# A macaron block on one core: expert down weights on 128 partitions with block-diagonal last rows, token column by a matmul, fifth group's weights without the token wait

## The chip, the cores and the metric

The kernel runs on 1 core of a Trainium2 chip. The metric is device time in microseconds (us) of one execution; lower is better. The engines named here: TensorE (PE, its weight loads PEld), VectorE (DVE), ScalarE (ACT), GpSimd (POOL) and SyncE (SP, which only issues DMAs). Sixteen DMA engines carry all transfers. GB is 10^9 bytes, KB is 1024 bytes.

## What is computed

A macaron block on x of 2048 tokens by 256 features: `x = x + 0.5*FFN(LN(x))`, then `x = x + attention(LN(x))` (16 heads, segments of 64, linear memory), then again `x = x + 0.5*FFN(LN(x))` with the same FFN weights. The FFN is what the change touches:

```python
logits = x @ gate_w.T                       # 64 experts
topk_w, topk_i = jax.lax.top_k(softmax(logits), 6)
buf[e, slot] = x[token]                     # at most CAP = 32 tokens of an expert
g = einsum('ech,ehi->eci', buf, w_gate)     # 256 -> 176
u = einsum('ech,ehi->eci', buf, w_up)
y = einsum('eci,eih->ech', silu(g) * u, w_down)   # 176 -> 256
out = sum over a token's experts of y * weight, plus a shared SwiGLU of width 352
```

All arithmetic is in float32. The weights of all 64 experts (64 x 3 x 176 x 256 values, 33 MB) are read in each of the two FFNs.

## The kernel before

The program is three blocks one after the other: `ffn(0, acc1)`, `attention()`, `ffn(1, out)`, with a barrier between. Nothing in the attention is touched.

**Routing (first part of an FFN).** DVE takes the statistics of 16 tiles of 128 tokens (`bn_stats`, L100), PE transposes the normalised x (L130) and makes the logits (L353), DVE picks six experts of each token, and from the masks (transposed by PE, L362) the best 32 tokens of each expert by repeated max and match_replace (`best`, L615 to L627). The result is `tokf` (L635): on partition e the 32 token numbers of expert e. Beside this PE makes eight of twelve units of the shared SwiGLU (`shared_unit`, L394) and their down products (`shared_down`, L380); DVE adds those into `x_sb` (`shared_sum`, L564).

**The token column.** The gather needs a token number on each partition: partition p of column g is slot p of group g. POOL stores `tokf` to DRAM (`slot_tok`, L296), waits, loads it back turned round as `tok_col` (L298), loads the whole list on every partition as `tok_row` (L301), and DVE casts `tok_col` to `src_i` (L638). POOL also writes the dispatch table (x and routing weights of each token, 2560 KB, L294), from which it gathers.

**Expert groups.** Four experts of 32 slots make a group of 128 rows; there are 16 groups. SP loads the weights of a group with four DMAs (`load_group`, L254 to L266): gate and up of 704 KB each, onto 128 partitions, and the down weights in two pieces, rows 0 to 95 of each expert on partitions 0 to 95 (384 KB, L263) and rows 96 to 175 on partitions 16 to 95 (320 KB, L265). Rows 0 to 15 of that second half are zeroed once by DVE (L543 for four buffers, L644 and L646 for the two in spare memory), and PE waits for all six (`spare_zero`, L465). There are six weight buffers (RING); groups 0 to 3 are loaded while routing runs. Group 4 lies in the memory of `route` and waits for `gw_ready`, `key_ready` and `tok_loaded` (L270 to L272); group 5 lies in `xw` and waits for the table's write and the second gather (L274); from group 6 on a load waits for the down product of six groups before (L277) and for the landing of the group ahead of it (L256, L262).

PE's loop (L470 to L481) for group c: transposes of gathered tokens of c+2 (`tokensT`), gate and up products of c+1 (`gate_up`, tiles of 32 columns, one expert each), `down(c)`, `dedup(c-1)` (a matmul that sums rows of the same token), `hiddenT(c+1)` (the hidden values turned over, two pieces of 96 rows). ACT does silu and copies out of PSUM (L506, L511, L515, L521), DVE the product (L677), the routing weight (L695) and the lists of equal tokens (L653, L691).

**The scatter.** POOL adds each group's 128 rows into the output in DRAM with an indirect DMA (L327). Every scatter waits until the one before has landed:

```python
if g0 + g > 0:
    pool.wait_ge(scattered, 16 * (g0 + g))
nc.gpsimd.indirect_dma_start(
    out=acc[:, :], out_offset=bass.IndirectOffsetOnAxis(ap=dst_i[:, g:g + 1], axis=0),
    in_=yo[g % 2], in_offset=None, compute_op=ALU.add).then_inc(scattered, 16)
```

Between two scatters POOL issues the gather of a later group (L306, four buffers). The first scatter waits for two DMAs that put `x_sb` into the output (L320, `acc_init`), which stand behind the fifth gather on POOL's queue.

## Time and profile before

| | us |
|---|---|
| median of 3 runs | 1317.9 (1313.64 to 1322.56) |
| the profiled execution | 1321.36 |
| its span, first to last instruction | 1319.5 |
| first FFN, from the span's start; its last scatter is issued at 204.2 | 0 to about 208 |
| second FFN | 1104 to the end |

The profile is one execution on the chip. The span is the time between the first and the last instruction; the execution's own time is 1.9 us more. The stage windows give, for a stretch of time, how long each engine was busy, the granted TensorE clock (PEclk, 1.00 is 2.4 GHz, 0.50 is 1.2 GHz), the mean busy share of the 16 DMA engines (packets overlap, so it can pass 1) and what they moved. In a timeline, [x <-Y] is the engine's idle time ahead of the row and what ended it.

### The profile page before, as it was taken

The page shows a single profiled execution, that of the slowest core. Times are in us where ns is not written, and L with a number is a line of the kernel's source. Part 1 is how long each engine was busy: PE and PEld are TensorE (multiplying, and loading weights), DVE is VectorE, ACT ScalarE, POOL GpSimd, SP SyncE. Part 2 cuts the span into 40 slices and gives each one's busy share as a digit, 9 for nine tenths or more (in the row PEclk, how much of TensorE's full clock was granted, in tenths as well). Part 3 has the DMA queues.
Part 4 walks back from the last instruction along what each step waited for, and adds up shares of the span by engine and source line. Part 5 has one row for each costly group of instructions (what it writes and reads, how often), then busy time and mean ns, then how long its engine had stood idle before and what let it go on. Part 6 is the DMA issues. An engine that isn't in the chain of part 4 may idle for free. (4 is left out here: it accounts for less than half of the span.)

```text
span 1319.5 us, 25581 instructions
## 1 busy us (share of the span) xinstructions
PE 1133.3 (86%) x9364; PEld 918.6 (70%) x9364; DVE 790.3 (60%) x2320; ACT 572.7 (43%) x1560; POOL 489.6 (37%) x656
## 2 busy tenths in 40 slices
PE   5977760799999999999999999999999972987861
PEld 4544530678888888888888888888888761644630
DVE  6742313767777777777677777777777626743310
ACT  3111111656655555555555555555555521211110
POOL 0123321244545444453544545354444510022322
PEclk9988885899999999999999999999999985988976
DMA  9899955200000000000000000000000207979983
GB/s 291 237 285 274 285 113 137 66 17 11 7 22 5 17 22 5 17 20 3 21 17 6 21 12 11 22 5 17 22 5 1 69 4 219 274 203 309 284 182 51
DMA packets 101035, 118.50 MB, mean 90 GB/s; under 512 B 5664, under 2 KB 96816, under 8 KB 100656
## 3 DMA queue, kind: packets, MB, share of 16 engines
q1 hardware_dynamic: 91024, 94.81, 26.1%
q0 software_dynamic: 9888, 22.06, 6.7%
q8 instruction: 76, 1.25, 0.4%
q14 instruction: 47, 0.39, 0.1%
HBM read 98.99 MB, written 17.86 MB: 89 GB/s over the span
## 5 line engine op out<-in xcount | busy, mean ns | idle before, releaser
L875 POOL TENSOR_TENSOR addend<-vraw,nb_head 64x512 f32<-64x512 f32 x126 | 160.8, 1276 | 180.8 <-ACT vraw L1165 175.9
L1179 ACT COPY mem<-bank 128x258 f32<-128x258 f32 x240 | 89.9, 375 | 303.8 <-PE bank L1052 281.4
L1042 PE MATMUL bank<-mem,sg_kq 128*128 128x129 f32 x1024 | 166.1, 284 | 4.6 <-ACT mem L1179 4.6
L1351 DVE SCALAR_TENSOR_TENSOR outs<-bank,rden,addend 128x128 f32<-128x128 f32 x512 | 156.5, 348 | 9.5 <-DVE rden L1346 0.6
L1052 PE MATMUL bank<-outs,pad 128*128 128x129 f32 x960 | 154.9, 284 | 6.1 <-DVE outs L1351 6.0
L901 POOL COPY outs<-outs 64x256 f32<-64x256 f32 x128 | 50.3, 393 | 294.6 <-DVE outs L1351 294.6
L1052 PEld LDWEIGHTS bank<-outs,pad 128*128 128x128 f32 x960 | 136.3, 192 | 24.2 <-issue 8.0
L1042 PEld LDWEIGHTS bank<-mem,sg_kq 128*128 128x128 f32 x1024 | 138.3, 192 | 13.4 <-ACT mem L1179 7.6
L976 PE MATMUL bank<-wv,xnT 128*128 128x128 f32 x1024 | 144.7, 275 | 1.8 <-DVE addend L1334 1.8
L893 POOL TENSOR_TENSOR pad<-neg_sk,own_half 128x256 f32<-128x256 f32 x240 | 142.0, 608 | 4.9
L1073 PE MATMUL bank<-wo,x_sb 128*128 128x256 f32 x512 | 138.6, 382 | 1.3 <-ACT x_sb L1187 1.3
L976 PEld LDWEIGHTS bank<-wv,xnT 128*128 128x128 f32 x1024 | 132.4, 191 | 4.3 <-DVE addend L1334 2.0
L1334 DVE TENSOR_TENSOR addend<-bank,rr 64x256 f32<-64x256 f32 x256 | 107.4, 420 | 35.9 <-PE bank L1022 31.8
L953 PE MATMUL bank<-xnT_hi,wqk_hi 128*128 128x512 f32 x256 | 113.1, 442 | 4.2 <-issue 1.3
L953 PE MATMUL bank<-xnT_hi,wqk_lo 128*128 128x512 f32 x256 | 101.9, 398 | 0.0
L953 PE MATMUL bank<-xnT_lo,wqk_hi 128*128 128x512 f32 x256 | 101.4, 396 | 0.0
L1346 DVE RECIPROCAL rden<-bank 128x2 f32<-128x2 f32 x256 | 43.6, 170 | 80.7 <-PE bank L1042 71.6
L1155 ACT ACTIVATE prob<-qraw,sh 128x64 f32<-128x64 f32 x252 | 84.5, 336 | 11.0 <-DVE sh L1312 4.2
L1073 PEld LDWEIGHTS bank<-wo,x_sb 128*128 128x128 f32 x512 | 84.9, 192 | 6.3 <-issue 1.5
L677 DVE TENSOR_TENSOR hid<-eg,bank 128x176 f32<-128x176 f32 x32 | 10.8, 337 | 121.2 <-ACT eg L511 121.2
L1187 ACT COPY x_sb<-bank 128x256 f32<-128x256 f32 x128 | 77.9, 610 | 0.6 <-PE bank L1064 0.6
L1273 DVE TENSOR_SCALAR prob<-bank 128x512 f32<-128x512 f32 x63 | 43.5, 691 | 49.7 <-PE bank L953 49.7
(190 smaller groups left out, 2053.6 us busy)
## 6 DMA issues: line engine op xcount, KB each, us to landing
wg<-in_w_gate SPq DMA_DIRECT2D x24, 704.0 KB, 5.9
wu<-in_w_up SPq DMA_DIRECT2D x24, 704.0 KB, 8.9
wd<-in_w_down SPq DMA_DIRECT2D x24, 384.0 KB, 7.5
wd<-in_w_down SPq DMA_DIRECT2D x24, 320.0 KB, 9.5
dispatch_table<-xw POOLq DMA_DIRECT2D x2, 2560.0 KB, 11.5
out_x<-x_sb POOLq DMA_DIRECT2D x6, 512.0 KB, 8.3
route<-in_w_gate SPq DMA_DIRECT2D x4, 704.0 KB, 5.3
route<-in_w_up SPq DMA_DIRECT2D x4, 704.0 KB, 8.3
```

What stands on the lines that cost most here:

```text
L875: nc.gpsimd.tensor_tensor(addend[r][rows, t0:t0 + 4, half, :], vraw[rows, :, :], nb_head[r][rows, :].unsqueeze(1).broadcast_to([SEG, 4, DV ...
L893: nc.gpsimd.tensor_tensor(pad[s % PADS][:, :, :], neg_sk[r][:, s // 2:NT:NT // 2, :], own_half[:, s % 2:s % 2 + 1].unsqueeze(2).broadcast_ ...
L953: mm = nc.tensor.matmul(out, a[r][:, w, k, :], b[:, k, cols], start=(n == 0), stop=(n == 3 * KC - 1))
L976: mm = nc.tensor.matmul(vbank[:, t * P:(t + 1) * P], xnT[:, k, tt:tt + P], wv[r][:, k, :], start=(k == 0), stop=(k == KC - 1))
L1042: mm = nc.tensor.matmul(bank[3][:, b * BM:b * BM + MV], sg_kq[r][:, b * (NT // 2) + s // 2, (s % 2) * P:(s % 2 + 1) * P], state[:, b, :], ...
L1052: mm = nc.tensor.matmul(bank[4][:, b * BM:b * BM + MV], pad[s % PADS][:, b, :], outs[s % 4][:, b, :], start=(s == 0 and b == 0), stop=True ...
L1073: mm = nc.tensor.matmul(bank[7][:, 0:D], attT[r][:, c * P:(c + 1) * P], wo[:, c, :], start=(c == 0), stop=(c == ROWG - 1))
L1155: nc.scalar.activation(segs(prob)[:, t, :], segs(smask)[:, t, :], ACT.Exp, bias=sh[:, t:t + 1], scale=SCALE, accum_out=rs[:, t:t + 1]).the ...
L1179: nc.scalar.copy(mem[:, :, :], bank[4][:, :].rearrange("p (b c) -> p b c", c=BM)[:, :, 0:MV]).then_inc(mem_ready, 1)
L1187: nc.scalar.copy(dst[:, :, :, u, :, :], src[:, :, :, 1 - u, :].rearrange("p b m (n c) -> p b m n c", c=ROWG)).then_inc(attT_ready, 1)
L1334: nc.vector.tensor_tensor(addend[r][other, t0 + m:t0 + 4:2, g, :], dot_banks[g][rows, 0:2 * P].rearrange("p (j c) -> p j c", c=P), rr[rows ...
L1351: nc.vector.scalar_tensor_tensor(outs[s % 4][:, b, 0:DV], rd[:, b, 0:DV], rden[:, b:b + 1], addend[r][:, b * (NT // 2) + s // 2, s % 2, :] ...
```

## The change

1. The down weights lie on 128 partitions: rows 0 to 127 of each expert as one matrix (512 KB); rows 128 to 159 of the four experts stacked on 128 partitions (4 x 32, 128 KB); rows 160 to 175 stacked on 64 partitions (4 x 16, 64 KB). That is three DMAs instead of two, of the same bytes. The hidden values' last 48 columns are spread by DVE into two block-diagonal pieces (`tail`: column block e is kept on the rows of expert e, zero elsewhere), PE turns three pieces over, and the down product is four tiles of 32 columns and two full matmuls. The zeroing of the spare rows and the wait for it go.
2. The token column is made on chip: DVE spreads `tokf` (`spread`), one matmul against a constant (`own_group`) ahead of the last early shared unit puts the column into PSUM, and DVE copies it to `src_i` and `tok_col`. The two constants are made by DVE from the identity once, at the start of the first FFN, ahead of the statistics, behind a wait for the constants' load. The load of `tok_row` moves behind the second gather on POOL's queue.
3. Group 4's load no longer waits for the token column.

```diff
 ADD_AT = 12
-HI = 96
-HO = FI - HI
+FT = FI - P
+TA = 32
...
+        own_row, own_group = own_set[:, 0:GE], own_set[:, GE:GE + NG]
         ln_st = sb(top, "ln_st", [P, NT, 6])
...
-                wd = [sb(scope, f"wd{f}{i}", [HI, GE, 2, D]) for i in range(RING - 2)]
+                wd = [sb(scope, f"wd{f}{i}", [P, GE + 2, D]) for i in range(RING - 2)]
...
-                    wd.append(spare[0:HI, 2 * NW:2 * NW + 2 * GE * D].rearrange("p (e j d) -> p e j d", e=GE, j=2))
+                    wd.append(spare[:, 2 * NW:2 * NW + (GE + 2) * D].rearrange("p (e d) -> p e d", d=D))
...
-                hT = [sb(scope, f"hT{f}{i}", [HI, 2, P]) for i in range(2)]
+                tail = [sb(scope, f"tail{f}{i}", [P, GE * FT]) for i in range(2)]
+                hT = [sb(scope, f"hT{f}{i}", [P, 3, P]) for i in range(2)]
...
                         if g >= RING:
-                            sp.wait_ge(wd_loaded[(g - 1) % RING], w_count(g - 1))
-                        nc.sync.dma_start(wd[r][:, :, 0, :], w_down[bass.ds(g * GE, GE), 0:HI, :].rearrange(
-                            "e p d -> p e d")).then_inc(wd_loaded[r], 16)
-                        nc.sync.dma_start(wd[r][HI - HO:HI, :, 1, :], w_down[bass.ds(g * GE, GE), HI:FI, :].rearrange(
-                            "e p d -> p e d")).then_inc(wd_loaded[r], 16)
+                            sp.wait_ge(wd_loaded[(g - 1) % RING], wd_count(g - 1))
+                        experts = slice(g * GE, (g + 1) * GE)
+                        nc.sync.dma_start(wd[r][:, 0:GE, :], w_down[experts, 0:P, :].rearrange("e p d -> p e d")
+                                          ).then_inc(wd_loaded[r], 16)
+                        nc.sync.dma_start(wd[r][:, GE, :], w_down[experts, P:P + TA, :]
+                                          ).then_inc(wd_loaded[r], 16)
+                        nc.sync.dma_start(wd[r][0:GE * TB, GE + 1, :], w_down[experts, P + TA:FI, :]
+                                          ).then_inc(wd_loaded[r], 16)
 
                     for g in range(NG):
                         if g == RING - 2:
                             sp.wait_ge(gw_ready, f + 1)
                             sp.wait_ge(key_ready, 2 * (f + 1))
-                            sp.wait_ge(tok_loaded, 16 * (f + 1))
...
                     pool.wait_ge(tok_ready, f + 1)
                     nc.gpsimd.dma_start(slot_tok.rearrange("o (e c) -> (o e) c", c=CAP), tokf[:, :]).then_inc(tok_stored, 16)
-                    pool.wait_ge(tok_stored, 16 * (f + 1))
-                    nc.gpsimd.dma_start(tok_col[:, :], slot_tok.rearrange("o (g p) -> p (o g)", p=P),
-                                        allow_slow_non_contiguous=True).then_inc(tok_loaded, 16)
-                    pool.wait_ge(zero_done, 16)
-                    nc.gpsimd.dma_start(tok_row[:, :], slot_tok.broadcast_to([P, E * CAP])).then_inc(row_loaded, 16)
-                    pool.wait_ge(src_ready, f + 1)
+                    pool.wait_ge(src_ready, 2 * (f + 1))
                     pool.wait_ge(table_done, 16 * (f + 1))
 
...
                     for g in range(XR):
                         gather(g)
+                        if g == 1:
+                            pool.wait_ge(tok_stored, 16 * (f + 1))
+                            pool.wait_ge(zero_done, 16)
+                            nc.gpsimd.dma_start(tok_row[:, :], slot_tok.broadcast_to([P, E * CAP])).then_inc(row_loaded, 16)
...
+                    def token_column():
+
+                        pe.wait_ge(tok_spread, f + 1)
+                        pe.wait_ge(fills, 3)
+                        nc.tensor.matmul(bank[0][:, 0:NG], spread[:, :, :].rearrange("e j c -> e (j c)"), own_group,
+                                         start=True, stop=True).then_inc(col_psum, 1)
+
                     for u in range(EARLY):
                         if u == MASKS_AT:
                             mask_transposes()
+                        if u == EARLY - 1:
+                            token_column()
                         shared_unit(u)
...
                     def hiddenT(c):
 
                         pe.wait_ge(ex_hid, g0 + c + 1)
-                        for j in range(2):
-                            mm = nc.tensor.transpose(bank[7][0:HI, j * P:(j + 1) * P], hid[c % 2][:, j * HO:j * HO + HI], ident)
-                        mm.then_inc(hT_psum, 1)
+                        nc.tensor.transpose(bank[7][:, 0:P], hid[c % 2][:, 0:P], ident)
+                        pe.wait_ge(tail_ready, g0 + c + 1)
+                        tails = tail[c % 2][:, :]
+                        nc.tensor.transpose(bank[7][:, P:2 * P], tails[:, 0:P], ident)
+                        nc.tensor.transpose(bank[7][0:GE * TB, 2 * P:3 * P], tails[:, P:GE * FT], ident).then_inc(hT_psum, 1)
 
                     def down(c):
                         pe.wait_ge(hT_ready, g0 + c + 1)
                         if c:
                             pe.wait_ge(y_ready, g0 + c)
-                        pe.wait_ge(wd_loaded[c % RING], w_count(c))
-                        for j in range(2):
-                            for e in range(GE):
-                                mm = nc.tensor.matmul(bank[4][e * CAP:(e + 1) * CAP, 0:D],
-                                                      hT[c % 2][:, j, e * CAP:(e + 1) * CAP],
-                                                      wd[c % RING][:, e, j, :],
-                                                      start=(j == 0), stop=(j == 1), tile_position=(0, e * CAP))
-                        mm.then_inc(down_psum, 1)
+                        pe.wait_ge(wd_loaded[c % RING], wd_count(c))
+                        for e in range(GE):
+                            nc.tensor.matmul(bank[4][e * CAP:(e + 1) * CAP, 0:D],
+                                             hT[c % 2][:, 0, e * CAP:(e + 1) * CAP],
+                                             wd[c % RING][:, e, :],
+                                             start=True, stop=False, tile_position=(0, e * CAP), skip_group_check=True)
+                        nc.tensor.matmul(bank[4][:, 0:D], hT[c % 2][:, 1, :], wd[c % RING][:, GE, :],
+                                         start=False, stop=False, skip_group_check=True)
+                        nc.tensor.matmul(bank[4][:, 0:D], hT[c % 2][0:GE * TB, 2, :], wd[c % RING][0:GE * TB, GE + 1, :],
+                                         start=False, stop=True, skip_group_check=True).then_inc(down_psum, 1)
...
-                    pe.wait_ge(spare_zero, RING * (f + 1))
...
-                        nc.scalar.copy(hT[c % 2][:, :, :], bank[7][0:HI, 0:2 * P].rearrange("p (j t) -> p j t", j=2)).then_inc(hT_ready, 1)
+                        nc.scalar.copy(hT[c % 2][:, :, :], bank[7][:, 0:3 * P].rearrange("p (j t) -> p j t", j=3)).then_inc(hT_ready, 1)
...
                 @block.vector
                 def _(dve):
-                    for r in range(RING - 2):
-                        nc.vector.memset(wd[r][0:HI - HO, :, 1, :], 0.0).then_inc(spare_zero, 1)
-                    nc.vector.memset(ep[:, :, E:EP], -1.0).then_inc(sentinel, 1)
+                    nc.vector.memset(ep[:, :, E:EP], -1.0).then_inc(fills, 1)
+                    if f == 0:
+                        dve.wait_ge(const_loaded, 32)
+                        nc.vector.reduce_sum(own_row, ident[0:E, 0:E].rearrange("p (g j) -> p j g", j=GE), axis=AX_X
+                                             ).then_inc(fills, 1)
+                        nc.vector.reduce_sum(own_group, ident[0:E, 0:E].rearrange("p (g j) -> p g j", j=GE), axis=AX_X
+                                             ).then_inc(fills, 1)
                     ln_vector(dve, 2 * f, xw, 1 if f == 0 else None)
...
                     nc.vector.tensor_scalar(tokf[:, :], ctop[:, :], -1.0, float(T), ALU.mult, ALU.add).then_inc(tok_ready, 1)
+                    dve.wait_ge(tok_ready, f + 1)
+                    dve.wait_ge(fills, 3)
+                    nc.vector.tensor_tensor(spread[:, :, :], tokf[:, :].unsqueeze(1).broadcast_to([E, GE, CAP]),
+                                            own_row.unsqueeze(2).broadcast_to([E, GE, CAP]), ALU.mult).then_inc(tok_spread, 1)
                     shared(5)
-                    dve.wait_ge(tok_loaded, 16 * (f + 1))
-                    nc.vector.tensor_copy(src_i[:, :], tok_col[:, :]).then_inc(src_ready, 1)
+                    dve.wait_ge(col_psum, f + 1)
+                    nc.vector.tensor_copy(src_i[:, :], bank[0][:, 0:NG]).then_inc(src_ready, 1)
+                    nc.vector.tensor_copy(tok_col[:, :], bank[0][:, 0:NG]).then_inc(src_ready, 1)
...
-                    nc.vector.memset(wd[RING - 2][0:HI - HO, :, 1, :], 0.0).then_inc(spare_zero, 1)
-                    dve.wait_ge(table_done, 16 * (f + 1))
-                    nc.vector.memset(wd[RING - 1][0:HI - HO, :, 1, :], 0.0).then_inc(spare_zero, 1)
...
 
                         if n == 0:
+                            dve.wait_ge(src_ready, 2 * (f + 1))
                             dve.wait_ge(row_loaded, 16 * (f + 1))
...
                         dve.wait_ge(ex_silu, g0 + c + 1)
                         nc.vector.tensor_tensor(hid[c % 2][:, :], eg[c % 2][:, :], bank[2][:, FI:2 * FI],
                                                 ALU.mult).then_inc(ex_hid, 1)
+                        dve.wait_ge(ex_hid, g0 + c + 1)
+                        for i0, n, o in ((P, TA, 0), (P + TA, TB, GE * TA)):
+                            mm = nc.vector.scalar_tensor_tensor(
+                                tail[c % 2][:, o:o + GE * n].rearrange("p (e i) -> p e i", e=GE),
+                                hid[c % 2][:, i0:i0 + n].unsqueeze(1).broadcast_to([P, GE, n]), 2.0,
+                                own_expert.unsqueeze(2).broadcast_to([P, GE, n]), ALU.mult, ALU.mult)
+                        mm.then_inc(tail_ready, 1)
```

SP's queue at groups 3 and 4 of the first FFN (`wg`, `wu`, `wd` are the buffers of gate, up and down weights, `route` is the memory of the fifth buffer); before:

```order
L257 DMA wg<-in_w_gate 128x4x352
L259 DMA wu<-in_w_up 128x4x352
L263 DMA wd<-in_w_down 96x4x256
L265 DMA wd<-in_w_down 80x4x256
L257 DMA route<-in_w_gate 128x4x352 [waits tok_loaded,key_ready,gw_ready]
L259 DMA route<-in_w_up 128x4x352
L263 DMA route<-in_w_down 96x4x256
L265 DMA route<-in_w_down 80x4x256
```

and of the change:

```order
L266 DMA wg<-in_w_gate 128x4x352
L268 DMA wu<-in_w_up 128x4x352
L273 DMA wd<-in_w_down 128x4x256
L275 DMA wd<-in_w_down 128x1x256
L277 DMA wd<-in_w_down 64x1x256
L266 DMA route<-in_w_gate 128x4x352 [waits key_ready,gw_ready]
L268 DMA route<-in_w_up 128x4x352
L273 DMA route<-in_w_down 128x4x256
L275 DMA route<-in_w_down 128x1x256
L277 DMA route<-in_w_down 64x1x256
```

The fifth group's first DMA has lost one wait, and each group has five DMAs.

DVE's queue from the token numbers to the first expert product, first FFN; before:

```order
L635 TENSOR_SCALAR tokf<-ctop 64x32 [waits cand_top]
L553 TENSOR_TENSOR shh<-sg,bank 96x512 [waits sh_silu]
L564 SCALAR_TENSOR_TENSOR x_sb<-bank,x_sb 128x512 [waits sh_down] x2
L638 CAST src_i<-tok_col 128x16 [waits tok_loaded]
L553 TENSOR_TENSOR shh<-sg,bank 128x512 [waits sh_down,sh_silu]
L553 TENSOR_TENSOR shh<-sg,bank 128x512 [waits sh_silu]
L564 SCALAR_TENSOR_TENSOR x_sb<-bank,x_sb 128x512 [waits sh_down] x2
L644 MEMSET route 16x4x256 [waits gw_ready,key_ready,mask_psum]
L646 MEMSET xw 16x4x256 [waits table_done]
```

and of the change:

```order
L661 TENSOR_SCALAR tokf<-ctop 64x32 [waits cand_top]
L664 TENSOR_TENSOR spread<-tokf,own 64x128 [waits fills,tok_ready]
L579 TENSOR_TENSOR shh<-sg,bank 96x512 [waits sh_silu]
L590 SCALAR_TENSOR_TENSOR x_sb<-bank,x_sb 128x512 [waits sh_down] x2
L668 CAST src_i<-bank 128x16 [waits col_psum]
L669 COPY tok_col<-bank 128x16
L579 TENSOR_TENSOR shh<-sg,bank 128x512 [waits sh_down,sh_silu]
L579 TENSOR_TENSOR shh<-sg,bank 128x512 [waits sh_silu]
L590 SCALAR_TENSOR_TENSOR x_sb<-bank,x_sb 128x512 [waits sh_down] x2
L706 TENSOR_TENSOR hid<-eg,bank 128x176 [waits gw_ready,ex_silu,key_ready,mask_psum]
L710 SCALAR_TENSOR_TENSOR tail<-hid,small 128x128 [waits ex_hid]
```

The cast now waits for a matmul's result in PSUM, and the two memsets ahead of the first product are gone.

## Rows read from the trace of the kernel before

**Rows 1.** POOL timeline, second FFN: start us, length us, engine, line, operation, tiles [idle <-releaser]

```profile
1165.92 1.03 POOL L306 DMA_INDIRECT xg<-dispatch_table,src_i  x1 [2.68 <-DVE src_i L638]
...
1196.04 1.70 POOL L327 DMA_INDIRECT out_x<-keys,dst_i  x1 [9.63 <-DMA out_x<-x_sb]
...
1278.06 1.59 POOL L327 DMA_INDIRECT out_x<-keys,dst_i  x1 [6.34 <-DMA out_x<-keys,dst_i]
...
1302.57 1.64 POOL L327 DMA_INDIRECT out_x<-keys,dst_i  x1 [6.83 <-DMA out_x<-x_sb]
1307.19 1.58 POOL L327 DMA_INDIRECT out_x<-keys,dst_i  x1 [2.98 <-ACT keys L521]
```

**Rows 2.** Timeline of SP's queue, second FFN, issue of groups 4 and 15

```profile
1165.52 0.39 SPq L257 DMA_DIRECT2D route<-in_w_gate  x1
...
1264.76 0.39 SPq L257 DMA_DIRECT2D wg<-in_w_gate  x1
```

**Rows 3.** Stage windows: window, length, busy us of PE, PEld, DVE, ACT, POOL, PEclk, DMA, GB/s

```profile
44.00:64.00 20.00, 20.00 (x62) 11.35 (x62) 14.79 (x32) 2.39 (x4) 2.41 (x4) 1.00 0.66 200
1108.00:1116.00 8.00, 0.00 (x0) 0.00 (x0) 7.58 (x39) 0.64 (x2) 0.00 (x0) 0.50 1.04 383
1116.00:1144.00 28.00, 26.75 (x127) 18.31 (x128) 19.00 (x80) 10.31 (x15) 0.00 (x0) 0.89 1.10 275
1144.00:1165.00 21.00, 21.00 (x69) 11.91 (x68) 15.92 (x32) 2.61 (x5) 3.49 (x4) 1.00 0.45 140
1166.00:1276.00 110.00, 84.25 (x783) 51.55 (x781) 35.16 (x143) 19.21 (x55) 32.34 (x27) 0.84 1.05 285
```

**Rows 4.** Two short stage windows of the second FFN, columns as in rows 3

```profile
1176.00:1180.00 4.00, 3.19 (x36) 1.85 (x32) 0.34 (x1) 1.06 (x3) 0.00 (x0) 0.50 1.05 341
1204.00:1208.00 4.00, 3.25 (x38) 2.09 (x42) 0.00 (x0) 0.37 (x1) 2.07 (x2) 0.50 1.07 357
```

**Rows 5.** The chain that ended last at the second FFN's start: start us, us, what

```profile
1104.25 0.91 DVE wd L543
...
1105.32 0.91 DVE wd L543
```

**Rows 6.** Timeline of DVE: first FFN's last statistics, second FFN's token steps

```profile
10.53 1.41 DVE L100 BATCH_NORM_STATS2 ln_st<-x_sb 128x6 f32<-128x256 f32 x4 [0.49 <-DMA x_sb<-in_x]
...
1159.07 0.17 DVE L635 TENSOR_SCALAR tokf<-ctop 64x32 f32<-64x32 f32 x1
...
1165.47 0.17 DVE L638 CAST src_i<-tok_col 128x16 int32<-128x16 f32 x1 [4.44 <-DMA tok_col<-slot_tokens]
...
1169.97 0.69 DVE L564 SCALAR_TENSOR_TENSOR x_sb<-bank,x_sb 128x512 f32<-128x512 f32 x1 [1.91 <-PE bank L380]
```

**Rows 7.** Timeline of PEld and PE, first FFN

```profile
11.03 0.31 PEld L345 LDWEIGHTS bank<-mats,gate_sb 64*128 64x128 f32 x2 [11.03 <-DMA small<-in_c_small]
...
71.23 0.67 PE L419 MATMUL bank<-mats,xg 128*128 128x128 f32 x2 [3.12 <-DVE xw L646]
...
74.12 1.40 PE L430 MATMUL bank<-wg,xgT 128*32 128x176 f32 x16
```

**Rows 8.** Timeline of PE, second FFN

```profile
1161.15 1.88 PE L394 MATMUL bank<-xnT,swg 128*128 128x512 f32 x4
...
1173.06 0.50 PE L419 MATMUL bank<-mats,xg 128*128 128x128 f32 x2 [3.12 <-DVE xw L646]
...
1175.10 1.40 PE L430 MATMUL bank<-wg,xgT 128*32 128x176 f32 x16
```

**Rows 9.** Groups by line, 1166 to 1320: xcount | busy us, mean ns | idle <-releasers

```profile
L449 PE MATMUL bank<-wd,hT 96*32 96x256 f32 x192 | 16.0, 460 | 0.5 <-ACT hT L515 0.5
...
L380 PE MATMUL bank<-swd,shh 128*128 128x256 f32 x44 | 11.3, 379 | 0.0
L419 PE MATMUL bank<-mats,xg 128*128 128x128 f32 x32 | 8.4, 350 | 25.9 <-DMA xg<-dispatch_table,src_i 22.8 <-DVE xw L646 3.1
...
L653 DVE TENSOR_SCALAR keys<-tok_row,tok_col 128x128 f32<-128x128 f32 x16 | 4.8, 297 | 0.0
```

More of the change, by code:

```diff
@@ L37 @@
 ADD_AT = 12
-HI = 96
-HO = FI - HI
+FT = FI - P
+TA = 32
+TB = FT - TA
 ROW = D + E
@@ L76, in macaron_kernel @@
         own_expert, spare_row = small[:, 0:GE], small[:, GE:GE + 1]
+        own_set = sb(top, "own_set", [E, GE + NG])
+        own_row, own_group = own_set[:, 0:GE], own_set[:, GE:GE + NG]
         ln_st = sb(top, "ln_st", [P, NT, 6])
@@ L146, in macaron_kernel @@
             "lg_psum", "lg_max", "lg_shift", "lg_exp", "lg_sum", "lg_rsum"))
-        sentinel, top8, top6, picked, chosen, gw_raw, gw_ready = (sem(n) for n in (
-            "sentinel", "top8", "top6", "picked", "chosen", "gw_raw", "gw_ready"))
+        fills, top8, top6, picked, chosen, gw_raw, gw_ready = (sem(n) for n in (
+            "fills", "top8", "top6", "picked", "chosen", "gw_raw", "gw_ready"))
         mask_psum, key_ready, key_top, key_rest, cand, cand_top, cand_rest, tok_ready = (sem(n) for n in (
             "mask_psum", "key_ready", "key_top", "key_rest", "cand", "cand_top", "cand_rest", "tok_ready"))
-        table_done, tok_stored, tok_loaded, row_loaded = (sem(n) for n in ("table_done", "tok_stored", "tok_loaded", "row_loaded"))
+        table_done, tok_stored, tok_spread, row_loaded = (sem(n) for n in ("table_done", "tok_stored", "tok_spread", "row_loaded"))
+        col_psum = sem("col_psum")
         src_ready, same_tmp, dup_cnt, dup_flag, dup_gap, dup_off, dst_sum, dst_ready = (sem(n) for n in (
@@ L190, in ffn @@
                 tokf = sb(scope, f"tokf{f}", [E, CAP])
+                spread = sb(scope, f"spread{f}", [E, GE, CAP])
                 tok_row = sb(scope, f"tok_row{f}", [P, E * CAP])
@@ L224, in w_count, with wd_count @@
                     return 32 * (f * per + g // RING + 1)
+                def wd_count(g):
+                    return w_count(g) // 32 * 48
                 def xg_count(g):
@@ L585, in _ @@
                     dve.wait_ge(top6, f + 1)
-                    dve.wait_ge(sentinel, f + 1)
+                    dve.wait_ge(fills, f + 3)
                     for t in range(NT):
```

3 lines of the change are left out of this document (2 added, 1 removed).

## The prediction

> **What bounds the kernel now.** I read the chain that ended last first. In the second FFN it runs, after routing, almost wholly through the scatters on POOL's queue, so the next view is POOL's timeline [rows 1]. The reader is to see two paces. The first scatter is issued at 1196.04 and the eleventh at 1278.06: 10 intervals in 82.02 us, 8.20 us each. Near the end two neighbours are 1307.19 - 1302.57 = 4.62 us apart. The scatters do the same work in both places. What differs is the DMA engines: from 1166 to 1276 their busy share is 1.05 and they move 285 GB/s [rows 3], and SP issues the last group's weights at 1264.76 [rows 2]. So a scatter takes 8.20 us while weights stream and 4.62 us after.
>
> This gives the rule for the whole sum. If the weight stream ends w us later, w/8.20 more scatters are done at the slow pace, and the end moves by w x (8.20 - 4.62)/8.20 = 0.437 w. If the first scatter comes a us earlier, the end moves by -0.563 a. The DMA stream and the start of the chain are the two quantities to find; PE is not one. It waits 22.8 us for gathers in this part [rows 9].
>
> Between the weights of groups 0 to 3 and group 4 the DMA engines are partly idle: (1 - 0.66) x 20 = 6.8 us in the first FFN, (1 - 0.45) x 21 = 11.6 us in the second [rows 3].
>
> **Change, the start of the chain.** *Second FFN.* Four memsets of 0.91 us, 1.07 us apart [rows 5], stand ahead of the statistics; they go, and routing starts 4 x 1.07 us earlier less what the ends cost, 4.0. Token numbers are ready at 1159.07 and the column at 1165.47 + 0.17 [rows 6]. In place of two DMA trips there is one DVE spread (nearest row, 128x128: 0.30 us, [rows 9]) and one small matmul ahead of the unit that starts at 1161.15 [rows 8]. By then DVE has done the steps between the two rows, so the column is ready near 1161.8, less 4.0. Gathers thus start about 7.8 us earlier, from 1165.92 [rows 1] to 1158. But PE does not start when they land. Its first transposes stood behind the last memset, at 1173.06 [rows 8]; with that gone they stand behind DVE's last shared sum, which ends at 1169.97 + 0.69 = 1170.66 [rows 6], less 4.0, plus 0.3 for the matmul: 1167.0. From these transposes to the first expert product it was 1175.10 - 1173.06 = 2.04 us [rows 8], part of it a wait for the second gather, which is gone; with 1.7 us the product starts at 1168.7 instead of 1175.10: 6.4 us earlier. The first group alone shows the new steps on its path: two DVE products after `hid` (0.30 us and less), one more transpose (8.4/32 = 0.26 us, [rows 9]) and a wider copy, 0.7 us together. Against this, these products ran at a granted clock of 0.50 after PE's idle stretch [rows 4]; the stretch is shorter now, and I count 1.5 us for a higher clock, of 0 to 3 us possible. a = 6.4 - 0.7 + 1.5 = 7.
>
> *First FFN.* The memsets hid under the loads of x there. What is new is that DVE waits for the constants ahead of its statistics. PE's row shows when they are there: 11.03 [rows 7]. Before, the last four of 16 statistics start at 10.53 and take 1.41 us [rows 6], ending at 11.94. Now all 16 come after 11.03 and two small sums: 11.4 + 4 x 1.32 = 16.7. Routing is 4.8 us later. The column is made 6.6 us sooner after `tokf`, but PE again waits for the shared sums: its idle of 3.12 us before 71.23 [rows 7] puts the end of the shared work at 68.1, so now 68.1 + 4.8 + 0.3 + 0.7 = 73.9, and the first expert product is at 75.5 instead of 74.12 [rows 7]. With the same 0.7 and 1.5 us, a = -0.6.
>
> **Change, the weight stream.** A group is 2112 KB = 2.163 MB. In the undisturbed stretch it moves at 275 GB/s [rows 3]: 7.87 us. Gate and up are 1.442 MB; the window after such an issue shows 357 GB/s [rows 4]: 4.04 us. That leaves 3.83 us for 0.721 MB of down weights, 188 GB/s or 11.8 GB/s per engine. Rows loaded onto all 128 partitions (tables and shared weights) move at 383 GB/s, 23.9 per engine [rows 3]. So the old down loads, on 96 and 80 partitions, run at half rate, and the 512 KB main part should gain: 32.8 kB per engine at 23.9 is 1.37 us.
>
> The two small loads are the doubtful part. Their DRAM side is an array of 4 experts outermost, while their other side has 128 or 64 partitions; every load of the kernel before has an outermost count of 16 or more on both sides. Split evenly by the outermost count they give four shares, so four engines carry 196.6 kB: 49.2 kB each. The trace has no such load. The ends: spread over 16 engines at 23.9, all down weights take 1.9 us and a group 5.9 (-1.9 us); on four engines with everything at 11.8, (32.8 + 49.2)/11.8 = 6.9 us, a group 11.0 (+3.1 us). I take four engines, the main part at 23.9 and the small loads at 11.8, the nearest row being that of the down weights themselves: 4.04 + 1.37 + 4.17 = 9.58 us, +1.7 us a group on those four engines. A load is complete only when its slowest engine is, and the next group's issue waits for that, so the other twelve only wait.
>
> The Trainium skill (DMA: Bandwidth & Descriptors, section Why a DMA increments its semaphore by 16 and not by 1) has the rule that a DMA runs on the largest number of engines up to 16 that divides the slowest dimension larger than 1 on both sides. By it the old loads (96, 80) use 16 and the new small ones 4; no run here shows the 4 yet. By that rule the sum is the one below, and without it the 16-engine rival's. By the Trainium skill (DMA: Bandwidth & Descriptors, section The descriptor swizzle) each engine of a 128-partition transfer writes one memory port, which agrees with 383 against 275 GB/s, and would by itself speak for the change.
>
> The stream's end: 16 x 1.7 = 27.2 us later for the bytes, less the idle stretch that group 4 now fills. First FFN: -6.8, and 3 us come back since group 5 waits for the second gather, which the first product at 74.12 follows closely and which does not come earlier here: w = 23.4. Second: -11.6 and 2 back: w = 17.6. Sharing with the table's write delays that write somewhat, but the gathers that need it now have no use before 1167.
>
> **What costs nothing.** Per group PE has one transpose more (0.26 us), and the down product goes from 16 tile passes (16.0/192 = 0.083 us each, 1.33 us) to 8 tile and 4 full ones (11.3/44 = 0.257): 0.66 + 1.03 = 1.69 us. That is 0.6 us, and DVE has 0.5 us more; both hide in the 22.8 us for gathers [rows 9]. Without that cover it would be 16 x 0.6 = 9.6 us per FFN.
>
> **The sum.** Stream: 0.437 x (23.4 + 17.6) = +17.9. Start: -0.563 x (7 - 0.6) = -3.6. Together +14.3 us against the profiled execution of 1321.36 us (its span of 1319.5 and 1.9 around it), which lies 3.5 above the median shown. From the median: 1317.9 + 14.3 = 1332.
>
> **Rivals.** *The small loads are cheap* (four engines, but at 23.9 since 12 others pause): 4.04 + 1.37 + 2.06 = 7.5, -0.4 a group; w = -10 and -16, 0.437 x -26 = -11.4, with the start -15, of which I keep some back for a slower scatter: 1305 to 1312, say 1309. For it: the 383 GB/s row; against: nothing traced is on four engines. *The loads spread over all 16*: -1.9 a group; the stream then runs into the ring of six (a load waits for the down product six groups before; group 15 goes out at 1264.76, not far from the scatters), so w is about -10 in each FFN, and thinner traffic takes perhaps 0.4 us from 20 slow scatters: -8.7 - 3.6 - 8 = 1298. *The scatter itself slows*: its 128 rows also pass the four crowded engines, and its landing is that of the slowest; from 8.20 to 9.0 us over some 22 slow scatters is +18 on top of the forecast: 1350. It decides from the first scatter on. *The early fifth group does nothing*, for lack of a free engine: then w is 7 and 10 higher, +7: 1339, inside the forecast's own range.
>
> **Chances.** Forecast 0.48, own range 1320 to 1345; cheap small loads 0.22; 16 engines 0.12; slower scatters 0.18. A measurement of this kernel can tell about 1% (13 us) from no change. Faster by more: 0.10 from the 16 engines, 0.06 from the cheap loads: 0.16. Within 1%: 0.02, 0.16 and 0.22 of the forecast's own (below 1331): 0.40. Slower by more: 0.26 of the forecast and 0.18: 0.44. The range 1300 to 1351 leaves out half of the 16-engine case and the worst of the slow scatters.
>
> **What would show it.** Right: the small down loads land several us after the main one; per group 9.5 to 11 us between SP's issues where it was (1264.76 - 1165.52)/11 = 9.02 [rows 2]; DMA share well under 1.05 while SP waits for landings; statistics of the first FFN from 11.4; first expert product of the second FFN 6 us earlier against its start. Wrong: SP's pitch below 9.0, or scatters under 8 us apart while weights stream.

## The result, and the profile after

The changed kernel takes 1295.93 us (median of 5 runs, 1294.84 to 1302.61) against 1319.48 for the kernel before beside it: ratio 0.9843 [0.9807, 0.9878], 1.6% faster. A second measurement (e9 below) gave 0.9848 [0.9826, 0.9871]. The forecast was 1332 us, slower, with a range of 1300 to 1351: wrong in sign and outside its range.

The profiled execution took 1302.61 us with a span of 1300.8, 18.7 us shorter than before; it is the slowest of the five runs, so 18.7 of the 23.6 us between the medians can be followed here. Attention between the two FFNs is the same (899.75 us from the first FFN's last scatter to the second FFN's first SP issue before, 899.82 after). The first FFN's last scatter comes 5.0 us earlier (204.22 to 199.26), the second FFN's 13.7 us earlier against its stage's start (that start is at 1103.97 before, 1099.08 after; all times "into the stage" below count from it). POOL's timeline of the second FFN, after, answers to [rows 1]:

```profile
1153.11 1.05 POOL L312 DMA_INDIRECT xg<-dispatch_table,src_i  x1 [2.12 <-DVE tok_col L669]
...
1181.11 1.70 POOL L337 DMA_INDIRECT out_x<-keys,dst_i  x1 [7.94 <-DMA out_x<-x_sb]
...
1257.01 1.59 POOL L337 DMA_INDIRECT out_x<-keys,dst_i  x1 [4.75 <-DMA out_x<-keys,dst_i]
...
1288.77 1.57 POOL L337 DMA_INDIRECT out_x<-keys,dst_i  x1 [3.00 <-ACT keys L543]
1293.25 1.56 POOL L337 DMA_INDIRECT out_x<-keys,dst_i  x1 [2.90 <-DMA out_x<-keys,dst_i]
```

The first scatter is 82.03 us into the stage instead of 92.07. The eleventh follows 75.90 us later: 7.59 us each instead of 8.20. The last two are 4.48 us apart, 4.62 before. So the loaded pace, which the prediction held fixed, fell. SP's queue, answering to [rows 2], first with group 4, then 5 and 15:

```profile
1137.68 0.37 SPq L266 DMA_DIRECT2D route<-in_w_gate  x1
...
1157.41 0.37 SPq L266 DMA_DIRECT2D xw<-in_w_gate  x1
...
1249.99 0.37 SPq L266 DMA_DIRECT2D wg<-in_w_gate  x1
```

Group 15 goes out 9.9 us earlier into the stage (150.9, was 160.8), not 17.6 later. Groups 5 to 15 are 9.26 us apart, little more than the 9.02 of [rows 2]. The stage windows, with the columns of [rows 3]:

```profile
1112.00:1136.00 24.00, 23.89 (x115) 15.56 (x114) 14.72 (x65) 8.51 (x13) 0.33 (x1) 0.98 0.97 294
1136.00:1156.00 20.00, 20.00 (x65) 11.18 (x64) 16.33 (x34) 2.26 (x4) 3.98 (x5) 1.00 0.75 268
1157.00:1260.00 103.00, 88.22 (x784) 54.89 (x786) 40.01 (x166) 21.67 (x56) 32.53 (x27) 0.97 0.91 285
```

In the loaded stretch the same 285 GB/s now take a DMA share of 0.91 instead of 1.05. The idle stretch ahead of the gathers fills from 0.45 to 0.75, and PE's granted clock in the loaded stretch is 0.97 instead of 0.84. The decisive view is that of the DMA queues between the first and the eleventh scatter: the hardware queue (mostly weights), its packets, MB and share of 16 engines' time, then the scatters with their median from issue to landing. Before (1195.9 to 1278.0):

```profile
q1 hardware_dynamic: 16074, 19.38, 86.1%
out_x<-keys,dst_i POOLq DMA_INDIRECT x10, 7.4
```

After (1181 to 1257):

```profile
q1 hardware_dynamic: 15449, 18.85, 76.4%
out_x<-keys,dst_i POOLq DMA_INDIRECT x10, 6.8
```

Per MB the weights held the 16 engines for 0.861 x 82.1 / 19.38 = 3.65 us before and 0.764 x 76.0 / 18.85 = 3.08 us after, 1.2 us less for a group of 2.163 MB; and a scatter landed 0.6 us sooner, as much as the pace fell. The packets in the two traces show which loads gained: between these scatters a 1024-byte packet of the weight queue (a row of down weights) took 77 ns on average before and 50 ns after, a 1408-byte packet (gate and up) 69 and 70 ns. What SP waited for while it issued groups 5 to 15 (total us, times, longest); before:

```profile
SPq L256 <- DMA wu<-in_w_up: 33.6, 7, 6.8
SPq L263 <- DMA wd<-in_w_down: 15.4, 6, 3.3
SPq L256 <- DMA xw<-in_w_up: 11.8, 2, 6.5
SPq L256 <- DMA route<-in_w_up: 4.4, 1, 4.4
...
SPq L263 <- DMA route<-in_w_down: 1.4, 1, 1.4
SPq L263 <- DMA xw<-in_w_down: 1.1, 1, 1.1
```

After:

```profile
SPq L273 <- DMA wd<-in_w_down: 21.0, 6, 4.6
SPq L265 <- DMA wu<-in_w_up: 20.9, 7, 5.5
...
SPq L265 <- DMA xw<-in_w_up: 7.4, 2, 3.9
SPq L273 <- DMA xw<-in_w_down: 4.0, 1, 4.0
...
SPq L265 <- DMA route<-in_w_up: 3.6, 1, 3.6
SPq L273 <- DMA route<-in_w_down: 1.7, 1, 1.7
```

Over all six buffers (`route` and `xw` are the two in spare memory) the waits for up loads fell from 49.8 to 31.9 us and those for down loads rose from 17.9 to 26.7 us, though the engines as a whole are less busy. More waiting for down loads at a lower share is the sign that the prediction gave for four crowded engines; up loads still cost SP more.

DVE and PE, answering to [rows 6 to 8]; DVE's start of the first FFN, then the token steps of the second:

```profile
10.19 0.26 DVE L567 TENSOR_REDUCE own<-mats 64x4 f32<-64x64 f32 x1 [9.27 <-DMA small<-in_c_small]
...
10.49 5.30 DVE L103 BATCH_NORM_STATS2 ln_st<-x_sb 128x6 f32<-128x256 f32 x16
...
1149.96 0.17 DVE L661 TENSOR_SCALAR tokf<-ctop 64x32 f32<-64x32 f32 x1
...
1152.57 0.17 DVE L668 CAST src_i<-bank 128x16 int32<-128x16 f32 x1 [0.33 <-PE bank L413]
```

PE in the second FFN, the token matmul and the first expert product:

```profile
1152.14 0.39 PE L413 MATMUL bank<-own,spread 64*128 64x16 f32 x2
...
1163.62 0.81 PE L449 MATMUL bank<-wg,xgT 128*32 128x176 f32 x16
```

The column is 2.6 us behind `tokf` instead of 6.4, and the first product comes 64.54 us into the stage instead of 71.13, at the full clock in this profile: 0.81 us for 16 instead of 1.40 (0.98 in e9, whose next 16 took 1.42).

### The profile page after: what moved, and what is told of

Same layout as the page of the kernel before. It is cut to its first block and busy times, and to the rows that moved or that the text cites. A ratio compares the mean times of both kernels' runs of the same rounds, so it can differ in the third digit from the quotient of the medians.

```text
span 1300.8 us, 25497 instructions
## 1 busy us (share of the span) xinstructions
PE 1150.3 (88%) x9272; PEld 928.6 (71%) x9272; DVE 797.3 (61%) x2378; ACT 577.8 (44%) x1560; POOL 488.3 (38%) x654
```

## The experiments

Each ran beside the kernel before, on the same chip as it; the median of the kernel before lay between 1314.4 and 1319.5 us, so the ratios are compared. The pace is that of scatters 1 to 11, the pitch that of SP's issues of groups 5 to 15, both from the timelines, first FFN / second FFN.

| kernel | median us | ratio, 95% interval | pace us | pitch us |
|---|---|---|---|---|
| before | 1319.48 | 1 | 8.59 / 8.20 | 9.20 / 9.03 |
| changed | 1295.93 | 0.9843 [0.9807, 0.9878] | 7.88 / 7.59 | 9.33 / 9.26 |
| e9 changed again | 1296.69 | 0.9848 [0.9826, 0.9871] | 7.70 / 7.50 | 9.16 / 9.39 |
| e1 column, fifth group | 1312.93 | 0.9978 [0.9952, 1.0003] | 8.04 / 7.91 | 9.46 / 9.52 |
| e2 down weights | 1301.96 | 0.9902 [0.9865, 0.9939] | 7.65 / 7.47 | 8.94 / 9.01 |
| e3 small loads re-laid | 1288.53 | 0.9807 [0.977, 0.9843] | 7.45 / 7.17 | 8.37 / 7.90 |
| e4 constants late | 1291.95 | 0.9831 [0.9793, 0.9868] | 7.34 / 7.66 | 9.23 / 9.24 |
| e5 small loads once | 1283.25 | 0.9755 [0.9731, 0.9779] | 7.23 / 6.80 | 7.86 / 7.67 |
| e6 fifth group waits | 1296.36 | 0.9859 [0.9827, 0.9891] | 7.80 / 7.41 | 8.97 / 9.12 |
| e7 = e3 and e4 | 1283.70 | 0.9752 [0.9727, 0.9776] | 7.33 / 7.47 | 8.37 / 8.23 |
| e8 before, memsets late | 1311.26 | 0.997 [0.9948, 0.9991] | 8.79 / 8.50 | 9.32 / 9.08 |
| e10 main load split | 1305.81 | 0.9921 [0.9897, 0.9945] | 7.96 / 7.88 | 10.08 / 10.09 |
| e11 small loads twice | 1326.13 | 1.0088 [1.0059, 1.0118] | 7.90 / 8.01 | 11.47 / 11.90 |
| e12 no stream | 1264.99 | 0.9622 [0.9585, 0.966] | 6.61 / 6.64 | none |

**e1: token column and early fifth group alone.** The kernel before with those hunks of the change; `wd`, `hT`, `down` and the memsets as before.

> The kernel before with two parts of the change alone: token column by the small matmul, and the fifth group's weights without the wait for the column. Down weights stay on 96 and 80 partitions, the memsets stay. Theory A (the loaded scatter pace fell from 8.20 to 7.59 us in the second FFN, and from 8.59 to 7.88 in the first, because the down loads hold the DMA engines for less time): here the pace stays at 8.1 to 8.6 us in both, and the gain is the earlier start and the earlier stream alone, 5 to 11 us of the change's 24: 1307 to 1313 us. Rival B (the pace fell because the chain starts earlier with the fifth group's weights already there): pace 7.6 to 7.9 us here too, and 14 us or more of gain: 1300 to 1306 us.

These two parts gain 0.2%, some 3 us with an interval that reaches no gain: far from rival B and below A's 5 to 11, though 1312.93 us is just inside A's range of times. The pace (8.04, 7.91) lies between the two theories in both FFNs, in the second just above B's range. In the second FFN neither the landing nor the share improved as in the changed kernel (1191.2 to 1270.3):

```profile
q1 hardware_dynamic: 16281, 19.61, 85.6%
out_x<-keys,dst_i POOLq DMA_INDIRECT x10, 7.2
```

In the first FFN the landing did fall, from 8.0 to 7.2 us (7.0 in the changed kernel), and with it the pace, without the new down loads. Neither theory has a reason for that.

**e2: down weights alone.** The kernel before with the other hunks: three loads on 128 and 64 partitions, block-diagonal tails, no memsets.

> The kernel before with the other part of the change alone: down weights on 128 partitions with the block-diagonal tails and no memsets; the token column still goes through DRAM, and the fifth group's load still waits for it. Theory A: loaded pace 7.5 to 7.9 us, groups 0 to 3 of the second FFN 7.0 to 7.3 us apart, 10 to 16 us of gain: 1303 to 1309 us. Rival B: pace 8.1 to 8.6 us, gain only from the missing memsets (4 us of start at 0.56, about 2 us): 1315 to 1319 us. The prediction's own price of the small loads, 1.7 us a group more, would give a pitch of the groups above 9.5 us and a time above 1325 us.

Theory A in gain (1.0%, 13 us) and pace, 0.03 us below its range in the second FFN; rival B and the prediction's price fail. Its queues (1177.8 to 1252.4) read as the changed kernel's:

```profile
q1 hardware_dynamic: 15132, 18.43, 76.2%
out_x<-keys,dst_i POOLq DMA_INDIRECT x10, 6.9
```

A 1024-byte packet took 49 ns here and 71.5 in e1. Of the change's 1.5%, 1.0 is in this part and 0.2 in e1's; the rest is inside the intervals.

**e3: the same small loads with another order of dimensions.**

```diff
-nc.sync.dma_start(wd[r][:, GE, :], w_down[experts, P:P + TA, :]
+nc.sync.dma_start(wd[r][:, GE, :], w_down[experts, P:P + TA, :].rearrange("e p d -> p e d")
...
-tail[c % 2][:, o:o + GE * n].rearrange("p (e i) -> p e i", e=GE),
+tail[c % 2][:, o:o + GE * n].rearrange("p (i e) -> p i e", e=GE),
```

> The changed kernel with the two small down loads laid out so that rows are outermost and experts inner on both sides (32 and 16 outermost instead of 4): the bytes are the same, and they are to be spread over 16 engines instead of four. Theory C (the four crowded engines end each load, so they set the pitch of the stream): 1 to 2 us a group less by bytes, of which the chain gives back some: pitch of the groups 8.3 to 8.9 us instead of 9.26, DMA share nearer to 1, time 1284 to 1291 us. Rival D (the pitch is set by the chain of scatters through the ring of six buffers, and four short loads cost nothing): pitch 9.1 to 9.4 us, time within 3 us of the changed kernel, 1293 to 1299 us.

Theory C. Bytes and packets are the same, and only the order in which they are named differs; against the mean of the changed kernel's two profiles (9.24 and 9.33) the pitch falls by 0.9 and 1.4 us, in the second FFN to 0.4 below the expected range, and that of groups 0 to 3 from 8.76 to 7.00 and from 7.25 to 6.11 us. The time is 0.4% better, but the intervals overlap; e7 against e4 shows the gain clear of the noise. SP's wait for down loads (groups 5 to 15, second FFN), 21.0 us in the changed kernel:

```profile
SPq L273 <- DMA wd<-in_w_down: 11.4, 6, 2.6
```

**e4: the constants awaited behind the statistics.** The two lines of the diff that wait and sum stand behind `ln_vector`.

> The changed kernel with DVE's wait for the constants, and the two small sums behind it, moved behind the statistics of the first FFN. Theory E (that wait makes the first FFN's routing 4 to 5 us later, and its end 0.56 of it): first scatter of the first FFN 3 to 5 us earlier, its last one 2 to 3 us earlier, 1292 to 1295 us. Rival F (the gathers of the first FFN are held by the table's write at 64.35 us, before and after alike, so the start of routing is hidden): first scatter within 1 us of 95.8, time within 1 us of the changed kernel.

Theory E: the first gather goes out 4.3 us earlier and so does the first product (70.57 instead of 74.87 us), and the scatters follow (the first at 88.93, the last at 188.79 us). These came 6.9 and 10.5 us earlier where 3 to 5 and 2 to 3 were expected; against the second profile of the changed kernel (e9) it is 4.6 and 5.9. POOL's and PE's timelines of the first FFN:

```profile
60.05 1.05 POOL L312 DMA_INDIRECT xg<-dispatch_table,src_i  x1 [2.12 <-DVE tok_col L669]
...
70.57 0.80 PE L449 MATMUL bank<-wg,xgT 128*32 128x176 f32 x16
```

The time is only 0.1 to 0.2% better, inside the intervals, so the gain is shown in the trace alone here.

**e9: the changed kernel again**, a measure for the rest.

> The changed kernel once more, as a measure beside the three that follow and of how far one profile's pace can be trusted. If paces are a property of the kernel: loaded pace 7.3 to 7.9 us in both FFNs, pitch of the groups 9.1 to 9.4 us, first scatter of the first FFN at 95 to 97 us, 1289 to 1298 us. If they are chance, differences as large as those between kernels (0.5 us of pace) show up here.

Its paces differ from the first profile's by 0.1 to 0.2 us. Its first scatter in the first FFN, at 93.49, is 2.3 us earlier and outside the expected range, though the first product is at 75.13 us, 0.3 later; its last scatter there, at 194.68, is 4.6 us earlier. A difference of 0.2 us in pace, 2 us at a first scatter or 5 us at a last one is thus no finding; the paces of e2 and e5 against the kernels that they came from differ by more in both FFNs.

**e5: small loads left out from group 6 on.** Later groups multiply with the small rows of the group six before, so the output is another.

```diff
+                        if g >= RING:
+                            return
                         nc.sync.dma_start(wd[r][:, GE, :], w_down[experts, P:P + TA, :]
```

> The changed kernel with the small down loads only for the first six groups of each FFN; groups 6 to 15 multiply with the stale tails of the buffer, so 196.6 kB a group are left out of the stream. Theory C (a group's loads last as long as their most loaded engine, here one of the four with small loads): pitch of the groups falls by 1.3 us or more, to 7.3 to 7.9 us, pace 6.9 to 7.2 us, 1280 to 1288 us, about as with the small loads on 16 engines or a little faster. Rival D (the chain sets the pitch): pitch 9 us or more, 1290 us or more.

Theory C: pitch down by 1.4 and 1.7 us, pace near 7 (0.03 above and 0.10 below its range), 0.9% of time. Of this e3, which keeps the bytes, has 0.4%.

**e7: e3 and e4 together.**

> The changed kernel with both edits: small loads with rows outermost (16 engines) and the constants awaited behind the statistics. If the two gains add up: first scatter of the first FFN at 86 to 90 us, pitch 7.8 to 8.4 us, pace 7.1 to 7.4 us, 1281 to 1287 us. If one covers the other: 1287 to 1291 us.

They add up in time: 2.5% faster than the kernel before, 0.9 to 1.0% better than the changed kernel and beyond its interval, more than the 0.4% of e3 and the 0.1 to 0.2% of e4. Against e4, which lacks only the re-laying, it is 0.8%, with intervals apart. The first scatter (91.10 us) and the second FFN's pace missed their ranges by 1.1 and 0.07 us. This is the best version that computes everything.

**e10: the main load in two, on 96 and 32 partitions.**

```diff
-nc.sync.dma_start(wd[r][:, 0:GE, :], w_down[experts, 0:P, :]...
+nc.sync.dma_start(wd[r][0:96, 0:GE, :], w_down[experts, 0:96, :]...
+nc.sync.dma_start(wd[r][96:P, 0:GE, :], w_down[experts, 96:P, :]...
```

> The changed kernel with the main down load cut into two, on partitions 0 to 95 and 96 to 127; bytes, rows and places are the same. Theory G (a load on 96 partitions moves its rows at little over half the rate of one on 128, and that is all that the change gains in the stream): pace back to 8.0 to 8.6 us in both FFNs, pitch 9.5 us or more, groups 0 to 3 of the second FFN with a DMA share over 1, 1304 to 1316 us. Rival H (the gain has another source, as the smaller second load): pace 7.4 to 7.9 us, within 5 us of the changed kernel; one more issue a group on SP costs at most 2 us of pitch and nothing on the chain.

The time and the pitch are theory G's; the pace is 0.04 and 0.12 us below G's range, in the second FFN inside rival H's. Groups 0 to 3 lie 9.83 and 8.87 us apart instead of 8.76 and 7.25, and the window of the second FFN's first groups shows the share over 1 at fewer GB/s than the 294 after:

```profile
1112.00:1136.00 24.00, 23.90 (x119) 16.43 (x118) 14.90 (x71) 10.03 (x15) 0.00 (x0) 0.91 1.01 260
```

The queues between the first and the eleventh scatter (1183.6 to 1262.4):

```profile
q1 hardware_dynamic: 14510, 17.45, 74.3%
out_x<-keys,dst_i POOLq DMA_INDIRECT x11, 7.3
```

Per MB that is 0.743 x 78.8 / 17.45 = 3.36 us of the engines instead of 3.08, so the load in two pieces holds them longer: 0.6 us a group, about half of what separates the kernel before (1.2), and the landing is back at 7.3. A 1024-byte packet took 61 ns instead of 50, a 1408-byte one 71. The share itself is no higher than the changed kernel's 76.4%. In the first FFN the pace (7.96) and the landing (7.1 us, 7.0 in the changed kernel) hardly moved; the loss there shows in the pitch alone. Half of the change's gain (0.7 of 1.5%) goes with this split. What the fourth issue on SP adds to the pitch wasn't taken apart.

**e6: the fifth group waits for the column again.**

```diff
 sp.wait_ge(key_ready, 2 * (f + 1))
+sp.wait_ge(src_ready, 2 * (f + 1))
```

> The changed kernel with one edit of the change undone: the fifth group's load waits for the token column again. Theory I (the fifth group goes out 14 us later in the second FFN but the sixth still waits for the second gather, so the stream loses only what the fifth group's load then shares with the gathers): sixth group issued 1 to 4 us later against the stage's start, last scatter 1 to 3 us later in each FFN, 1298 to 1303 us. Rival J (the idle stretches of 6.8 and 11.6 us that the prediction counted come back in full at 0.437): last scatters 3 and 5 us later, 1303 to 1307 us. Rival K (nothing): within 2 us of the changed kernel's 1296.

In time rival K: 0.1 to 0.2% of difference. Theory I's first half is there (group 5 goes out 2.4 us later in both FFNs), but by group 15 the stream has caught up: 151.9 us into the stage, 150.9 and 152.1 in the changed kernel. In this profile POOL waited for ACT's `keys` at five scatters of the second FFN (20.4 us), where the first profile of the changed kernel shows none between its first and eleventh.

**e8: the kernel before with its memsets behind the statistics.**

> The kernel before with its four memsets moved behind the statistics. If the memsets held up routing in the second FFN as the prediction says: first scatter of the second FFN 88 to 89 us after the stage's start instead of 92.07, its last one 2 to 4 us earlier, the first FFN unchanged within its noise of 2 us, 1312 to 1316 us against 1317 of the kernel before. If their place is hidden: first scatter at 91.5 to 92.5 us.

The first product of the second FFN comes 66.4 us into the stage instead of 71.13, 4.7 earlier (the prediction had 4.0), and the first scatter at 85.25, 6.8 earlier where 3 to 4 were expected; the last one is 5.6 earlier instead of 2 to 4, and 1311.26 us is 0.7 below the expected range. The first FFN's first scatter, at 90.94, also moved by 3.8 us, more than the noise allowed for, with its first product only 0.7 earlier. The gain is 0.3%, so a third of e2's 1.0% may be the memsets.

**e11: small loads made twice.** A second copy of both goes into an extra tile, from group 6 on.

> The changed kernel with the two small down loads of groups 6 to 15 made twice, the second time into a tile that nobody reads. This measures the price of the small loads, which the prediction put at 4.17 us a group (at 11.8 GB/s on four engines). If they run at the rate of the traced packets (1024 bytes in 46 to 49 ns, four engines, 49.2 kB each): 2.2 to 2.4 us a group, pitch of the groups 11.2 to 11.9 us, last scatters 6 to 12 us later, 1306 to 1318 us. If the prediction's price held: pitch 13 us or more and over 1325 us. If they are covered (four engines have room, or they use all 16): pitch under 10.2 us and under 1304 us.

The pitch grows by 2.2 us (9.24 to 11.47) and 2.6 us (9.33 to 11.90): the traced rate on four engines, not the prediction's 4.17. The time missed the range by 8 us, up to where the prediction's price was to show (over 1325), and the last scatters theirs: with group 15 issued 22 and 26 us later, they came 14 and 15 us later than in the changed kernel's two profiles on average, 0.6 of it where the rule says 0.437. SP's longest wait while it issued groups 5 to 15 (total, times, longest):

```profile
SPq L275 <- DMA again<-in_w_down: 37.4, 7, 6.0
```

**e12: no weight loads from group 6 on.** `load_group` is called for the first six groups alone; later groups multiply with the weights of the group six before, so the output is another.

> The changed kernel without the weight loads of groups 6 to 15 (they multiply with the weights of the group six before). It asks what the pace is when nothing streams. Theory A (the loaded pace is the scatter's landing slowed by weight traffic): scatters 2 to 11 are 4.6 to 5.4 us apart as at the end of the kernel before, and 1235 to 1255 us. Rival L (products and copies of a group set a floor near the loaded pace): 6 us or more apart, above 1260 us.

Rival L, in pace and time. Theory A is right in the landing alone: it falls to 3.8 us, but the scatters stay 6.6 us apart, since they then wait for ACT's `keys` behind a PE that is busy all the time. The landing between scatters 1 and 11 of the second FFN:

```profile
out_x<-keys,dst_i POOLq DMA_INDIRECT x10, 3.8
```

POOL's longest wait in the same stretch (total us, times, longest):

```profile
POOL out_x L336 <- ACT keys L542: 35.1, 9, 4.8
```

A stage window of the first FFN, with the columns of [rows 3] (PE 59.34 of 60 us, DMA share 0.26):

```profile
90.00:150.00 60.00, 59.34 (x533) 38.40 (x531) 28.79 (x122) 15.30 (x40) 22.42 (x19) 1.00 0.26 46
```

## Why the prediction was wrong, point by point

- **"The small loads at 11.8": the term that was mis-sized.** The mechanism held: few engines carry them (e3: another order of the same bytes takes 0.9 and 1.4 us off the pitch; and the wait for down loads grew). By the Trainium skill (DMA: Bandwidth & Descriptors, section Why a DMA increments its semaphore by 16 and not by 1) a DMA runs on the largest number of engines up to 16 that divides the slowest dimension larger than 1 on both sides; e3 and e11 agree with four before the re-laying. The price was wrong: 2.2 and 2.6 us (e11) instead of 4.17. I had taken the rate of the old down loads from the nearest row; e10 and the packets show what that rate goes with: 96 and 80 partitions (77 ns a packet), not small size. With 2.4 us the sum for a group is 9.58 - 1.8 = 7.8 us, and w is 16 x (-0.1) less the idle stretches, -5.4 and -11.2, where -2.5 and -9.9 were measured. That nearness is in part luck. Groups 0 to 3 of the second FFN, which no scatter disturbs, lie further apart than with the old loads: 7.25 us, against 6.61 before, 5.62 in e1 and 6.39 in e8, where the forecast had 1.7 us more. And e6, in which the fifth group does not fill the idle stretch, has w = -3.9 and -8.9 all the same. What the idle stretches were to give is not shown; where w in the second FFN comes from stays open.
- **"8.20 us while weights stream": the step that failed.** Beside loads that hold the engines for less time the scatter lands sooner: from 7.4 to 6.8 us in the second FFN (8.0 to 7.0 in the first), the pace falling by 0.7 and 0.6. The forecast let the new loads act on the stream's end alone. Idle engines by themselves are not the gain: in e3 the 16 engines are busier than in the changed kernel (share 0.98 instead of 0.94 between scatters 1 and 11) and the landing is 6.6 us. I had this as 0.4 us in one rival alone.
- **The start.** First FFN: -0.6 forecast; -1.0 in one profile, +1.3 in the other. DVE did wait for constants (statistics end at 15.8; 16.7 forecast; e4 prices the wait at 4.3 us of the start), and the first product came at 74.87 us (75.5 forecast). Second FFN: 7 forecast; 10.0 and 8.4. The first product was 6.6 us earlier (6.4 forecast). What was too small is the step from it to the first scatter: 17.5 us (19.2 in e9) instead of 20.9, where 0.8 us was counted for the higher clock less the new steps.
- **The sum, with what was measured.** The rule with a = -1.0 and 10.0, w = -2.5 and -9.9 gives -0.5 and -10.0, of the 18.7 us in the spans. The pace gives the rest: a loaded stretch of 86 and 82 us lets through more scatters, 86 x 4.62 x (1/7.88 - 1/8.59) = 4.2 us and 82 x 4.62 x (1/7.59 - 1/8.20) = 3.7 us. Together -18.4. Of the 33.0 us between the forecast's +14.3 and this profile's -18.7, the price of the small loads and w have 23, the pace 8, the start 1.5. The agreement does not prove the parts, since the rule itself fails below.
- **"PE is not one."** Right at this pace, with little to spare: PE's wait for gathers fell from 22.8 us [rows 9] to 12.0, and the extra products stayed hidden in this profile, though POOL waited for `keys` at five scatters of e6. But e12 puts PE's floor at 6.6 us, not at the 4.62 that the rule gives an unloaded scatter. That pace is seen at the last groups alone, and in e11 the end moved by 0.6 of the stream's delay.
- **The rivals.** "The small loads are cheap" was near on the price (2.06 us) but not on the stream: the pitch did not fall by 0.4, and w was -2.5 and -9.9 instead of -10 and -16; "spread over all 16" came near the time by a mechanism that needs e3's edit; "the scatter itself slows" has the sign wrong; "the early fifth group does nothing" is right in time (e6), not for lack of a free engine (the share of the idle stretch rose from 0.45 to 0.75) but because the stream catches up.

Open stays why e1 lowers the pace by 0.6 and 0.3 us with the old loads; its landing is 0.8 us shorter in the first FFN and 0.2 in the second. So that the down loads lower the pace is shown for the second FFN (e2, e1, e10), while in the first e1 has most of the fall without them and e10 gives little of it back. One profile each is little to go by, since e8, with the old stream too, lies 0.2 and 0.3 above the kernel before.

## What to carry to other kernels

A transfer on the path of a stream also costs those who share its engines: price the time that it holds the engines, not only its own end, and let the pace of a chain of scatters vary with it. The new layout of the down loads was worth 0.7 to 1.0% here (e2 less what the memsets may be, and e10); the order of dimensions of a small load, which changes no byte, another 0.4% (e3) to 0.8% (e7 against e4). Before a price is taken from the nearest row, ask which property of that row makes it slow.

## What the runs showed of the hardware

A scatter of 128 rows of the same size landed in 3.8 us with no weight stream, 6.8 us beside the changed kernel's and 7.4 beside the old one. The queue's share does not order the landings (e10: 74.3% and 7.3 us; e3: 79.6% and 6.6); the engines' time per MB of weights does better: 3.65 us per MB and 7.4 us before, 3.45 and 7.2 in e1, 3.36 and 7.3 in e10, 3.08 and 6.8 after, 2.92 and 6.6 in e3, all in the second FFN. A row of 1024 bytes of down weights took 77 ns onto 96 and 80 partitions and 50 ns onto 128 and 64. The same 192 KB of small loads, named with 4 or with 32 and 16 in the outermost place, made 0.9 to 1.4 us of difference a group. PE's busy share in the loaded stretch rose from 84.25/110 = 77% [rows 3] to 88.22/103 = 86%, and its mean granted clock from 0.84 to 0.97 of 2.4 GHz; the first product, 1.40 us before [rows 8], took 0.81 us in this profile and 0.98 in e9's.
